# All eight tiles of the shared expert ahead of the routed blocks

**Profile.** How to read it: one execution, slowest core, us unless ns; L and a number is a source line. 1 busy time by engine, 2 the same in 40 slices (tenths; PEclk the granted TensorE clock), 3 DMA queues, 4 the chain that set the end, 5 groups by cost and what they waited for, 6 DMA issues and landing times. The chain is left out here.

```text
span 1186.1 us, 22899 instructions
## 1 busy us (share of the span) xinstructions
PE 1072.2 (90%) x7488; PEld 889.0 (75%) x7488; DVE 840.3 (71%) x1878; ACT 634.5 (53%) x1154; POOL 376.4 (32%) x407
## 2 busy tenths in 40 slices
PE   4899999999999999999999996899387889877995
PEld 4799999999999999999999985655274334477553
DVE  5578778777877877877787765577558675364775
ACT  3566556656656655665665644366122567642661
POOL 4334223413413422331341401833132233405231
PEclk9899999999999999999999996999777899968998
DMA  7900000000000000000000007532235200064234
GB/s 210 194 22 15 1 14 15 13 0 13 13 0 13 13 0 13 13 1 12 0 0 1 1 1 276 142 98 82 89 80 101 57 2 3 2 259 123 82 94 129
DMA packets 39636, 65.19 MB, mean 55 GB/s; under 512 B 7254, under 2 KB 30646, under 8 KB 38422
## 3 DMA queue, kind: packets, MB, share of 16 engines
q1 hardware_dynamic: 33686, 52.70, 16.7%
q0 software_dynamic: 5376, 11.17, 2.9%
q10 hardware_dynamic: 512, 0.53, 0.2%
HBM read 39.95 MB, written 17.87 MB: 49 GB/s over the span
## 5 line engine op out<-in xcount | busy, mean ns | idle before, releaser
L448 ACT ACTIVATE a_pt_hi<-a_t_ps 128x512 fp32r<-128x512 f32 x256 | 139.3, 596 | 108.0 <-PE a_t_ps L649 107.6
L525 DVE TENSOR_REDUCE a_neg_max<-a_s_ps 128x1 f32<-128x1024 f32 x128 | 156.1, 1220 | 37.3 <-PE a_s_ps L175 37.0
L533 DVE TENSOR_TENSOR a_pt_lo<-a_t_ps,a_pt_hi 128x512 fp32r<-128x512 f32 x256 | 164.2, 683 | 8.0 <-ACT a_pt_hi L448 1.0
L339 POOL TENSOR_TENSOR a_rrms<-a_msq,a_minus_half 128x8 f32<-128x8 f32 x32 | 52.5, 1640 | 333.4 <-DVE a_msq L509 333.4
L173 PE MATMUL a_pv_ps<-a_pt_hi,a_v_hi 128*128 128x256 f32 x512 | 154.6, 302 | 1.0 <-DVE a_ot_lo L539 1.0
L502 DVE CUSTOM_DVE_ANT_0 a_junk<-a_qkv 128x128 f32<-128x128 f32 x256 | 99.1, 387 | 78.7 <-ACT a_qkv L412 72.5
L436 ACT ACTIVATE a_probs<-a_s_ps,a_neg_max 128x1024 f32<-128x1024 f32 x128 | 143.6, 1122 | 4.1 <-DVE a_neg_max L525 4.1
L175 PE MATMUL a_pv_ps<-a_pt_hi,a_v_lo 128*128 128x256 f32 x512 | 144.3, 282 | 0.0
L174 PE MATMUL a_pv_ps<-a_pt_lo,a_v_hi 128*128 128x256 f32 x512 | 144.1, 282 | 0.0
L412 ACT ACTIVATE a_qkv<-a_mm_ps 128x384 f32<-128x384 f32 x124 | 61.0, 492 | 154.7 <-PE a_mm_ps L175 154.7
L649 PE MATMUL a_t_ps<-m_ident,a_probs 128*128 128x128 f32 x1024 | 132.9, 272 | 0.1
(11 more groups left out here) (260 smaller groups left out, 2413.5 us busy)
## 6 DMA issues: line engine op xcount, KB each, us to landing
moe_w_sb<-in_w SPq DMA_DIRECT2D x8, 1408.0 KB, 11.8
sorted_rows_moe<-a_blank SPq DMA_DIRECT2D x8, 771.0 KB, 19.9
moe_xg<-sorted_rows_moe SPq DMA_DIRECT2D x48, 128.5 KB, 2.1
a_w_raw<-in_w_qkv SPq DMA_DIRECT2D x16, 384.0 KB, 3.0
moe_w_sb<-in_w2a SPq DMA_DIRECT2D x2, 2048.0 KB, 23.0
moe_rows<-results SPq DMA_DIRECT2D x16, 256.0 KB, 5.0
a_wo_raw<-in_w_o SPq DMA_DIRECT2D x1, 2048.0 KB
moe_w_sb<-in_w2b SPq DMA_DIRECT2D x2, 768.0 KB, 16.1
```

Of the source, the lines that this page charges most:

```text
L339: nc.gpsimd.tensor_tensor(rrms[:, tiles, :].rearrange("p t c -> p (t c)"), msq[:, tiles, :].rearrange("p t c -> p (t c)"), minus_half[:, : ...
L448: nc.scalar.activation(pt_hi[J % 2][:, 4 * a:4 * a + 4, (t % 2) * P:(t % 2 + 1) * P], t_ps[a][:, :, :], ACT.Copy).then_inc(p_hi_out, 1)
L525: nc.vector.tensor_reduce(neg_max[:, q:q + 1], s_ps[q][:, :], AX.X, ALU.max, negate=True).then_inc(s_max, 1)
L533: nc.vector.tensor_tensor(pt_lo[t // 2 % 2][where], t_ps[a][:, :, :], f32(pt_hi[t // 2 % 2][where]), ALU.subtract).then_inc(p_lo_out, 1)
```

**Old kernel.**

| | us |
|---|---|
| median of 3 runs | 1188.1 |
| lowest and highest run | 1187.47, 1195.46 |
| time of the profiled execution | 1187.79 |
| its span in the profile | 1186.1 |
| TensorE matmuls busy | 1072.2 (90%) |
| VectorE busy | 840.3 (71%) |
| ScalarE busy | 634.5 (53%) |
| GpSimd busy | 376.4 (32%) |
| mixture moe1: first scatter issued, first block load issued, gather issued | 740.61, 762.36, 838.57 |
| mixture moe3: first scatter issued, first block load issued, gather issued | 1070.34, 1092.70, 1168.94 |

**Reference program.**

```python
def _L0_ffn_ref(x, gate_w, w1, w2, w3, sw1, sw2, sw3):
    # DIM 256, INTER 176, 16 experts, the best 2 for each token, shared expert of 352
    scores = softmax(t @ gate_w.T)
    weights, indices = top_k(scores, 2)
    for e in range(16):
        w_e = sum(where(indices == e, weights, 0.0), axis=-1)
        y = y + _swiglu(t, w1[e], w3[e], w2[e]) * w_e[:, None]
    z = _swiglu(t, sw1, sw3, sw2)          # the shared expert
    return y + z
```

**Modification.** The shared expert's tiles are no longer divided into six and two: on TensorE, ScalarE and VectorE all eight run ahead of the first block, and none behind the last. The waits that let tile 6 follow the blocks go, and the blocks' start on TensorE waits for eight tiles instead of six.

```diff
-    EARLY = 6
...
 # ScalarE
-            for t in range(EARLY):
+            for t in range(NT):
                 shared_tile(t)
...
             y_of(b, b % 2)
             y_of(b + 1, (b + 1) % 2)
-            for t in range(EARLY, NT):
-                shared_tile(t)
...
 # VectorE
-            for t in range(EARLY):
+            for t in range(NT):
                 shared_tile(t)
                 if t == 1:
                     set_owners()
...
                 if t:
                     shared_add(t - 1)
-            shared_add(EARLY - 1)
+            shared_add(NT - 1)
...
             ht_of(BLOCKS - 1, (BLOCKS - 1) % 2)
-            for t in range(EARLY, NT):
-                shared_tile(t)
-                if t > EARLY:
-                    shared_add(t - 1)
-            shared_add(NT - 1)
             if "vector" in more:
                 more["vector"](dve)
...
 # TensorE
-                if t == EARLY:
-                    pe.wait_ge(b_hid, BLOCKS)
...
-            shared_tiles(0, EARLY, count)
+            for t in range(NT):
+                shared_up(t)
+                if t == 0:
+                    count()
+                else:
+                    shared_down(t - 1)
+                shared_ht(t)
+            shared_down(NT - 1)
...
-            pe.wait_ge(h_lo_out, EARLY)
-            pe.wait_ge(y_out, EARLY)
+            pe.wait_ge(h_lo_out, NT)
+            pe.wait_ge(y_out, NT)
             x_t(0, 0)
             x_t(1, 1)
             up(0, 0)
...
             down(b + 1, (b + 1) % 2)
-            shared_tiles(EARLY, NT, lambda: None)
```

More of the change, by code:

```diff
@@ L1215, in shared_ht @@
                 after(pe, h_lo_out, t)
-                if t == EARLY:
-                    pe.wait_ge(b_ht_out, BLOCKS)
                 for k in range(3):
@@ L1225, in shared_down @@
                 after(pe, y_out, t - 1)
-                if t == EARLY:
-                    pe.wait_ge(b_y_out, BLOCKS)
                 q = t % 2
```

**After the run.** Run time went up by 0.56%.

The changed kernel takes 1195.84 us (median of 20 runs, 1193.19 to 1199.01) against 1187.86 us for the kernel before in the same runs (median of 20). The ratio is 1.0056 with a 95% interval of 1.0044 to 1.0068, so it is 6.7 us slower (5.2 to 8.1); the two medians lie 8.0 us apart. The profiled execution took 1199.01 us, the longest of the 20 and 3.2 us above their median, with a span of 1197.1 us; that of the kernel before lay at its median. So the two traces differ by more (11.0 us of span) than the kernels do.

A forecast was written before the change was run, and what follows sets the result against it. Each mixture was taken as bound in turn by the scatter of sorted rows, the routed blocks on TensorE and the gather. 5.8 + 5.8 - 2.4 = 9.2 us on 1188.1 gave 1197.3, called 1197.0 us, range 1193.0 to 1201.0.

The forecast's parts named there:

- The step on the start: Ahead of the first block, each mixture: two more tiles, 6.56 us less 0.78 us slack, start the blocks 5.8 us later.
- The step on what comes back: Behind the blocks, under the gather: 2.4 us come back in the first mixture, nothing in the second.
- The term for TensorE's clock at the start of the blocks: First block's matmuls: they may meet a warmer TensorE, so a little may come back, 1197.3 to 1197 us.
- The strongest way to the other side: First mixture's sums start much earlier, blocks' start hides one tile per pair, 3.3 us each: about 2 us left, 1190 us.

**Why the prediction was right.**

The main cause of the measured 6.7 us is the delayed start of the blocks: two more shared tiles at 3.28 us each stand ahead of the first block in the order of TensorE, ScalarE and VectorE, and only some 0.65 us of them fall into a wait for the scatter that was there anyway. In the traces the blocks began 6.12 us later in the first mixture and 6.66 in the second; with seven tiles ahead, 2.7 and 2.6 us later. The Perfetto Trace Analysis page of the Trainium skill (section Tensor Engine Instruction) says that ScalarE and VectorE execute strictly in the order of their queue; the trace agrees: ScalarE's first copy of expert weights starts at 1106.67, directly behind its part of the eighth tile (1106.15 to 1106.64).

The step on the start held, in its mechanism and nearly in its size. The forecast was 5.8 us for each mixture, two tiles of 3.28 us less 0.78 us of slack, in which VectorE was done with the sixth tile and the first block still waited for its rows. The tiles came out at 3.28 to 3.31 us. The slack came out at 0.65 and 0.68: from the last tile's transposes to the first block's it was 4.20 and 4.22 us before and 3.55 and 3.54 after. The 0.1 us missing from the 0.78 are what TensorE takes after VectorE's last add even when nothing else holds it (0.10 us in the kernel after). The slack was also less sure than it looked: in the second mixture one scatter had taken 1.70 us where its neighbours took 0.96, and in another kernel with six tiles ahead, where none did, no slack was left. The rest of the 6.66 us is 0.77 us between the first and the second tile of the second mixture, which followed each other by 6.11 us instead of 5.34: the granted clock was 0.50 throughout (1077.6 to 1083.5 us), where it had risen to 1.00 some 4 us after the first tile before. Why it rose later is not shown.

The step on what comes back is the one that missed, though its amount nearly held. It took VectorE's wait for the gather's third pair, 9.81 us after the issue, to end last with the late tiles or without, so that 2.4 us would come back in the first mixture and nothing in the second. No trace without late tiles shows that wait. VectorE waits for the first pair (4.3 to 4.8 us after the issue) and mostly for the second (6.35 to 7.9), and then adds pair after pair without a wait; the third pair of the first mixture began at 9.11, 9.92 and 10.27 us in three kernels. The 9.81 belonged to one gather, whose eight issues took SyncE 5.06 us instead of 3.97. The first mixture's end took 13.91, 14.73 and 15.08 us without the late tiles, against 17.02 and 16.93 with them: 2.4 us less in the mean, between 1.9 and 3.1 in the single traces. That the forecast names the same 2.4 is in part luck. In the second mixture the sums ended 13.31 us after the gather's issue in the kernel before, some 0.5 of it by that wait for the third pair, and 12.85 in another kernel with two late tiles; without them they ended at 12.66 where the second pair landed at 7.45, and at 11.56 in the kernel after, where it landed at 6.35. So 0.2 to 1.3 us come back there, by the gather's landing. With the two late tiles left out altogether, the kernel was 3.8 us faster than before (1.1 to 6.5).

The term for TensorE's clock at the start of the blocks was called "a little" and taken at 0.3 us. In the pair of traces the blocks of the second mixture came out 1.2 us shorter and those of the first 0.1 longer. The first block's first eight matmuls of the second mixture, in the kernel before:

```profile
1096.12 2.38 PE L1264 MATMUL moe_u_ps<-moe_rows,moe_xt 128*64 128x352 f32 x8
```

In the kernel after the same eight took 1.40 us. In that mixture the three traces with six tiles ahead took 2.38 to 2.62 us for them and 74.05 to 75.15 for all blocks (1.00 of the 75.15 a wait for a block's rows), the three with seven or eight 1.40 and 72.80 to 72.83. In the first mixture it is not so: the only one of six traces at 1.40 is that of the kernel before, and all three with seven or eight ahead took 2.61 or 2.62. TensorE's idle time just before doesn't decide it either: it was 1.21 us in the trace at 1.40 and 0.56 in those three. So the change did not bring the full clock as such; whether the 1.2 us of the second mixture are its doing stays open. The page TensorE: Matmul & The Clock Gate of the Trainium skill (Part 1) gives the two clocks as 1.2 and 2.4 GHz, the lower one being the default that activity releases; the granted clocks of 0.50 and 1.00 and the 2.62 and 1.40 us of the same eight matmuls fit that.

In sum, 8.9 us were forecast and 6.7 measured (5.2 to 8.1), so the change came out 2.2 us smaller than forecast. In the pair of traces the starts cost 12.8 us and not 11.6, the ends gave back 5.2 and not 2.4, and the blocks 1.1 and not 0.3: 12.8 - 5.2 - 1.1 = 6.5 us. The misses partly offset each other, and the forecast time of 1197 lies 1.2 us above the measured 1195.84.

The strongest way to the other side, 1190 us, needed the sums of the first mixture to start much earlier than 9.81 us after the issue and one tile of each pair to be hidden at the start. The sums' third pair began 0.7 us earlier than that in one kernel without late tiles and 0.1 and 0.5 later in the two others, and of each pair of tiles only 0.65 and 0.68 us were hidden at the start.

That the change costs time also shows from the other side of the split. With one tile moved, seven ahead and one behind, the kernel was level with the one before (0.8 us slower, -1.4 to +3.1). Each start is 2.6 to 2.7 us later there, but the one tile left behind fits under the gather in the first mixture, whose end takes 14.41 us, 2.6 less than before: about half of what the starts cost. The eighth tile costs another 3.4 us or more ahead of the blocks, and the first mixture's end is no shorter for it (13.91 to 15.08 us).

**What to carry to other kernels.**

Work used to fill a wait is free only up to the end of the wait: read from the row of the next stage what releases it and by how much the filler ends earlier, and beyond that count each moved piece at its full period. The same holds where it was taken from: two tiles under the first mixture's gather cost 2.4 us and one cost nothing, so the halves of a move have to be priced apart. Both readings need more than one trace: the slack ahead of the blocks was between 0 and 0.8 us in six starts with six tiles, and the wait for the gather's third pair, 9.81 us after its issue, was seen in one trace and did not come again. The Perfetto Trace Analysis page of the Trainium skill (section Optimization Strategy) says that interleaving stretches with different limits may make a kernel faster; here the split over both waits, ahead of the blocks and behind them, was the interleaving, and giving it up cost 6.7 us.

**What the runs showed of the hardware.**

TensorE's granted clock at the start of the blocks varied between kernels with equal instructions there. Stretches of 4 us of the kernel with six ahead and none behind, start of the blocks in moe1 (the stretch, its length, the busy time with the number of instructions of TensorE's matmuls, its weight loads, VectorE, ScalarE and GpSimd, the granted clock, the DMA engines' share and GB/s):

```profile
764.00:768.00 4.00, 2.90 (x10) 1.43 (x12) 3.18 (x3) 1.52 (x4) 3.84 (x6) 0.50 0.39 114
768.00:772.00 4.00, 4.00 (x18) 1.42 (x14) 2.75 (x7) 1.80 (x5) 3.06 (x3) 0.65 0.00 0
772.00:776.00 4.00, 4.00 (x29) 2.11 (x30) 2.95 (x10) 2.93 (x6) 0.49 (x1) 1.00 0.38 98
```

and of the kernel after, with eight ahead:

```profile
772.00:776.00 4.00, 3.23 (x14) 1.32 (x12) 1.48 (x3) 0.77 (x2) 0.07 (x1) 0.62 0.00 0
776.00:780.00 4.00, 4.00 (x26) 1.89 (x26) 2.86 (x10) 2.88 (x6) 0.00 (x0) 0.95 0.16 49
```

Both pay 2.61 or 2.62 us for the first eight matmuls, but the second group of eight took 2.04 us in the first kernel and 1.40 in the second, which has the full clock sooner: their blocks took 75.43 and 74.12 us. The 1.3 us between them are more than a third of a tile's price, and the blocks' instructions are the same. The gather varied as well: its second pair landed between 6.35 and 7.61 us after the issue of the same eight transfers in the second mixture of four kernels, three without a late tile and one whose single late tile was done before. Differences of 1 to 2 us between two single traces therefore needed the other kernels beside them before they could be read.
